# A two-layer graph network on one core: one setup block in place of three, narrower columns and fewer gathered groups in the first layer, x1's products ahead of its turns

## The chip, the cores and the metric

One core of one Trainium2 chip. The metric is the device time of one execution in microseconds (us), the median of three runs.

## What is computed

There are 6250 nodes with 128 features and 100,000 edges sorted by destination. The reference, cut to what matters:

```python
def sage(x, src, dst, W, b, R):
    agg = segment_sum(x[src], dst); deg = segment_sum(ones, dst)
    return (agg / maximum(deg, 1))[:, None] @ W + b + x @ R

h   = relu(sage(x, src, dst, W1, b1, R1))          # 128 -> 16
x1  = layernorm(x + sage(h, src, dst, W2, b2, R2)) # 16 -> 128
m   = gelu(layernorm(concat(x1[src], edge_attr) @ V1 + c1) * g1 + be1) @ V2 + c2
u   = gelu(layernorm(concat(x1, segment_sum(m, dst)) @ Wu + bu) * gu + beu)
out = layernorm(x1 + u + x1)
```

## The kernel before

The nodes lie in NT = 49 tiles of 128. The kernel goes through these stages, each in one or more blocks; a block ends when all its engines and DMAs have.

**Setup, three blocks.** The first (lines 159 to 350) loads destinations and weights, finds each group's (1024 edges) smallest destination `base0` and the place of each edge behind it, `rel0`, and folds the weights. Its first load, `dsti` (line 193), is of short pieces; the reductions, transposes and weights wait on it or stand behind it in DVE's order. The second block (lines 400 to 551) prepares columns. A column is 128 edges in a row; sorted, they span few nodes. For each column it makes `lo` (source mod 128) and `comp` (source // 128 times W, plus the destination's distance from the column's first node), and for each batch of B columns the first node, `bbase`, and the places of the rows, `pos`. POOL makes masks with a chain of fourteen selects (line 463) and then fills the first 64 partitions of `sums` (line 469); DVE casts, reduces, reads back products of PE. It also loads x into `x1s`, whole. The third block (lines 572 to 661) loads x again in seven chunks of seven tiles: PE turns them (line 607), ACT copies them to SBUF (lines 632, 633), PE multiplies by W1 and R1 (line 615), DVE splits the result into three bfloat16 parts (`split`, line 387), SP stores them to a table in DRAM (`tab_p`), ACT keeps a copy in SBUF (line 637, `table`).

**First layer, two passes** (`fast_pass`, lines 808 to 1000; once over products of x, once over h). The edges are shared between two ways of summing. The first NGA = 37 groups are *gathered*: POOL fetches rows of the table by indirect DMA, eight gathers of 128 rows per group (line 717, four row buffers, indices loaded by SP at line 826), DVE makes one-hot matrices of the destinations (line 963, two buffers), and PE multiplies (`sum_rows`, line 877). The other edges lie in 486 *columns*, 54 batches of B = 9, W = 14 nodes wide. DVE makes two one-hots per column, `lo_hot` (128 wide, line 934) and `comp_hot` (2*HB = 50*W = 700 wide, line 935), in six buffers; PE multiplies them (two products of 350 columns, line 894, three PSUM slots), which gives counts by source tile and node; ACT casts these to `counts` (line 926). When a batch is whole, PE multiplies counts by the 49 tiles of the table (`apply`, line 855, in seven parts, one behind each column from the third on). DVE makes `place` and copies the sums (lines 942, 944), PE brings them to the right nodes (`bring`, line 866), DVE adds them to `sums` (line 951). A group's product is added by the same line; the place in `sums` is read into a register of DVE first.

All of it is written out by hand for six batches and four groups; that body runs IT = 9 times, the first written separately, then in a loop of eight turns. At which batch a group's one-hots, product and add stand is in a dictionary:

```python
GROUP = {0: -1, 1: 0, 3: 1, 4: 2}          # batch in the body -> group
need(pool, f_sum, g - 3)                   # line 839: a gather waits for the sum 4 groups back
need(v, f_sum, g - 1)                      # line 962: one-hots wait for the sum 2 groups back
```

If a column, a batch or a group spans too many nodes, the flag `general` is set (lines 496 to 504), and after the fast pass both sums are formed again by a general path (lines 1675 to 1678, `sum_pass0`) from 98 gathered groups.

**Between the passes** (`hidden_stage`) h is formed; **x1** (`x1_stage`, lines 1113 to 1264) follows the second pass: in batches of four tiles, PE makes z (line 1144), DVE adds x and takes moments (lines 1183 to 1194, `front`), ACT takes the root, DVE the reciprocal (`invert`, lines 1201, 1203), POOL normalises (line 1232, then clears a stretch of `sums`, line 1236), PE turns the tile (line 1153), ACT copies it, PE makes the second layer's table (line 1163), ACT squares and DVE scales it (line 1210, `scale_table`), SP stores it. There are D = 3 buffers, and `front` of batch m waits for x1 of batch m - D (line 1181). The orders on PE and DVE:

```python
for m in range(NBT):        # PE
    turn(pe, m)
    if m + 2 < NBT: z_products(pe, m + 2)
    if m > 0: table_products(pe, m - 1)
for m in range(NBT + D):    # DVE: front(m), invert(m - 1), scale_table(m - D)
```

The second layer's edges (`sum_pass1`) and the update (`update_stage`) follow.

Of the kernel before, what the change touches and what calls it, by code (L numbers as in the profile page):

```python
# [34 lines left out]
P = 128  # L35
# [5 lines left out]
W = 14  # L41
B = 9
# [3 lines left out]
def gnn(nc, x, src, dst, ea, A, out):  # L46
# [28 lines left out]
    NGA = 37  # L75
    EA = NGA * GE
    NCOL = -(-(E - EA) // P)
    DUP = NCOL * P - (E - EA)
    NB = NCOL // B
    BR = P // B * B  # L80
    NBLK = -(-NCOL // BR)
    HI = NT + NT % 2
    HB = HI // 2 * W
    LB = BR // B
    IT = 9
    assert NCOL % B == 0 and NB == 6 * IT and NGA == 4 * IT + 1 and NBLK * BR <= 512
    assert DUP < P and HB <= 512 and B * W <= P

# [12 lines left out]
    with ctx:  # L101
# [47 lines left out]
        S = sb0("S", [TC, H0 + 1])  # L149
        WR1 = sb0("WR1", [C, 2 * H0])  # L150
# [7 lines left out]

        with ExitStack() as tmp:
            def ts_(name, shape, dt=f32):  # L160
                return tmp.enter_context(nc.sbuf_tensor(name, shape, dt))

            dsti = ts_("dsti", [P, NG * G], i32)
            dstf = ts_("dstf", [P, NG * G])
            iotai = ts_("iotai", [P, 2 * HB], i32)
            mins = ts_("mins", [P, NG])
            maxs = ts_("maxs", [P, NG])
            mm = ts_("mm", [NG, 2])
            basef = ts_("basef", [1, NG])
            spanf = ts_("spanf", [1, 1])  # L170
            ones = ts_("ones", [1, P])
            W1a = ts_("W1a", [C, H1])
            W1b = ts_("W1b", [P, H1])
            W2 = ts_("W2", [P, HH, C])
            Wub = ts_("Wub", [C, C])
            b2b = ts_("b2b", [P, C])
            W1c, b1c, buc = ts_("W1c", [C, H1]), ts_("b1c", [P, H1]), ts_("buc", [P, C])
            avg = ts_("avg", [P, P])
            stat = ts_("stat", [P, 6])
            tr = ts_("tr", [P, 7, P])  # L180
            tr2 = ts_("tr2", [P, HH, EC])
            s_dst, s_w, s_wc = sem("s_dst"), sem("s_w"), sem("s_wc")
            s_pool, s_id = sem("s_pool"), sem("s_id")
            s_v, s_zero, s_avg, s_fold = sem("s_v"), sem("s_zero"), sem("s_avg"), sem("s_fold")
            s_minmax, s_tmm, s_mm, s_row = sem("s_minmax"), sem("s_tmm"), sem("s_mm"), sem("s_row")
            s_rowsb, s_bb = sem("s_rowsb"), sem("s_bb")
            s_cent, s_tr, s_trsb, s_prod = sem("s_cent"), sem("s_tr"), sem("s_trsb"), sem("s_prod")

            with nc.Block() as block:
                @block.sync  # L190
                def _(sp):

                    sp.dma_start(dsti[:, 0:(NG - 1) * G].rearrange("p (g j) -> p g j", j=G),
                                 dst[0:(NG - 1) * GE].rearrange("(g p j) -> p g j", p=P, j=G)).then_inc(s_dst, 16)
                    sp.dma_start(dsti[:, (NG - 1) * G:], edges(dst[LAST:E])).then_inc(s_dst, 16)
                    sp.dma_start(W1a[:], A["L1_W1"][0:C, :]).then_inc(s_w, 16)
                    for q in range(P // EC):
                        sp.dma_start(W1b[q * EC:(q + 1) * EC, :], A["L1_W1"][C:C + EC, :]).then_inc(s_w, 16)
                    sp.dma_start(W2[:], A["L1_W2"].rearrange("(h p) c -> p h c", p=P)).then_inc(s_w, 16)
                    sp.dma_start(Wub[:], A["L1_Wu"][C:2 * C, :]).then_inc(s_w, 16)  # L200
                    sp.dma_start(Wua[:], A["L1_Wu"][0:C, :]).then_inc(s_w, 16)
                    for to, name in ((g1x[:, 0:H1], "L1_g1"), (b1c[:], "L1_b1"), (b2b[:], "L1_b2"),
                                     (buc[:], "L1_bu")):
                        sp.dma_start(to, A[name][None, :].broadcast_to((P, to.shape[1]))).then_inc(s_w, 16)

                    sp.dma_start(WR1[:, 0:H0], A["L0_W1"]).then_inc(s_wc, 16)
                    sp.dma_start(WR1[:, H0:2 * H0], A["L0_R1"]).then_inc(s_wc, 16)
                    for to, name in ((b1b, "L0_b1"), (be1b, "L1_be1"), (gub, "L1_gu"), (beub, "L1_beu")):
                        sp.dma_start(to[:], A[name][None, :].broadcast_to((P, to.shape[1]))).then_inc(s_wc, 16)
                    sp.wait_ge(s_zero, 1)  # L210
                    for k in range(PARTS):
                        sp.dma_start(SWR2[k * H0:(k + 1) * H0, :], A["L0_W2"]).then_inc(s_wc, 16)
                    sp.dma_start(SWR2[HZ:HZ + H0, :], A["L0_R2"]).then_inc(s_wc, 16)
                    sp.dma_start(SWR2[HZ + H0:KZ, :], A["L0_b2"][None, :]).then_inc(s_wc, 16)
                    sp.wait_ge(s_wc, (6 + PARTS + 2) * 16)

                @block.gpsimd
                def _(pool):
                    nc.gpsimd.iota(iotai[:], [[1, 2 * HB]], base=0, channel_multiplier=0)
                    nc.gpsimd.memset(SWR2[:], 0.0).then_inc(s_zero, 1)  # L220
                    nc.gpsimd.memset(ident[:], 0.0)
                    nc.gpsimd.memset(avg[:], 1.0 / C)
                    nc.gpsimd.memset(S[:], 0.0).then_inc(s_pool, 1)
                    pool.wait_ge(s_pool, 1)
                    nc.gpsimd.affine_select(out=ident[:], in_=ident[:], compare_op=ALU.not_equal, fill=1.0, base=0,
                                            pattern=[[-1, P]], channel_multiplier=1).then_inc(s_id, 1)
                    for k in range(PARTS):
                        nc.gpsimd.affine_select(out=S[:, 0:H0], in_=S[:, 0:H0], compare_op=ALU.not_equal,
                                                fill=1.0, base=-k * H0, pattern=[[-1, H0]],
                                                channel_multiplier=1).then_inc(s_pool, 1)  # L230
                        pool.wait_ge(s_pool, k + 2)
                    nc.gpsimd.affine_select(out=S[:, H0:H0 + 1], in_=S[:, H0:H0 + 1], compare_op=ALU.not_equal,
                                            fill=1.0, base=-ONE, pattern=[[-1, 1]],
                                            channel_multiplier=1).then_inc(s_pool, 1)

                @block.vector
                def _(v):
                    n = [0]

                    def link(ins):  # L240

                        n[0] += 1
                        ins.then_inc(s_v, 1)
                        v.wait_ge(s_v, n[0])

                    nc.vector.memset(epsb[:], EPS)
                    nc.vector.memset(halfs[:], -0.5)
# [1482 lines left out]
```

## Time and profile before

| | us |
|---|---|
| median of three runs (lowest, highest) | 2255.69 (2253.82, 2257.43) |
| the profiled execution | 2248.03 |
| its span | 2246.1 |
| PE busy | 1718.7 (77%) |
| DVE busy | 1705.4 (76%) |
| POOL busy | 1504.3 (67%) |
| ACT busy | 1256.4 (56%) |
| gathers of the first layer, from `tab_p` and `tab_h` | 303.5 and 302.9, 296 each |
| casts to `counts` | 649.9, 972 of them |
| granted clock of TensorE, mean | 0.873 of full speed |

The profile is of one execution; busy times are those in which an engine has at least one instruction under way. The "idle before" of a group is time in which its engine had nothing, put down to what ended it; "issue" means that the profile shows nothing it waited for. Starts are more to be trusted than durations where instructions overlap: the time from one start to the next is what an instruction costs its engine. The profiled execution's own time is the one to which sums of its durations are compared; it lies 7.66 us under the median.

### The profile page before, as it was taken

Reading aid. Unit: us, or ns where it says so; the run is one execution under the profiler, and the core shown is the slowest. Engines: PE = TensorE matmul, PEld = TensorE weight load, DVE = VectorE, ACT = ScalarE, POOL = GpSimd, SP = SyncE. Lnnn points to the kernel's source line nnn. Section 1 sums busy time; section 2 is a strip of 40 time slices with the busy share of each in tenths; the row PEclk is TensorE's granted clock in tenths of the full one; section 3 lists DMA queues with packets and bytes.
Section 4 is the critical chain, followed back from the end, with each engine's and each line's share of the span. In section 5 each row is a group of like instructions: output and inputs, shape, how many; then the busy total and the mean of one; then the engine's idle time right before and its main releaser. Section 6 shows DMA issues by size and latency. Waiting matters only on the chain. (4 is left out here: it accounts for less than half of the span.)

```text
span 2246.1 us, 52080 instructions
## 1 busy us (share of the span) xinstructions
PE 1718.7 (77%) x14546; PEld 1214.6 (54%) x14546; DVE 1705.4 (76%) x6154; ACT 1256.4 (56%) x1783; POOL 1504.3 (67%) x1520
## 2 busy tenths in 40 slices
PE   1567887886788788736588887788788887888796
PEld 1445554555455555535266665566566565656574
DVE  4357888883788789735388888888888888888846
ACT  0157888882888788713255454554544545545523
POOL 3047777773777777734577777777777777777625
PEclk9998999996899999957688888988988889888888
DMA  4211001000110000002444444444444444444301
GB/s 96 58 23 15 14 14 15 14 14 14 18 15 13 14 14 14 14 16 73 124 126 128 121 126 121 128 125 120 130 121 126 128 123 127 127 121 126 103 10 48
DMA packets 145365, 161.39 MB, mean 72 GB/s; under 512 B 74952, under 2 KB 118599, under 8 KB 145223
## 3 DMA queue, kind: packets, MB, share of 16 engines
q0 software_dynamic: 56576, 125.79, 22.2%
q1 hardware_dynamic: 88646, 34.21, 6.0%
q14 instruction: 116, 0.94, 0.1%
q8 instruction: 27, 0.44, 0.1%
HBM read 147.81 MB, written 12.06 MB: 71 GB/s over the span
## 5 line engine op out<-in xcount | busy, mean ns | idle before, releaser
L717 POOL DMA_INDIRECT rows<-tab_x,idx x784 | 781.2, 996 | 266.4 <-issue 232.8
L926 ACT CAST counts<-banks 128x700 bf16<-128x700 f32 x972 | 649.9, 796 | 121.9 <-PE banks L894 115.2
L894 PE MATMUL banks<-comp_hot,lo_hot 128*128 128x350 bf16 x1944 | 471.7, 331 | 121.8 <-DVE comp_hot L935 108.3
L717 POOL DMA_INDIRECT rows<-tab_p,idx x296 | 303.5, 1025 | 171.5 <-issue 88.7
L935 DVE TENSOR_SCALAR comp_hot<-wide,comp 128x700 bf16<-128x700 f16 x972 | 390.7, 402 | 8.6 <-issue 8.6
L1325 PE MATMUL banks<-WQ,eaT 32*128 32x289 f32 x1568 | 234.5, 499 | 188.6 <-DVE s L1415 187.2
L717 POOL DMA_INDIRECT rows<-tab_h,idx x296 | 302.9, 1023 | 95.4 <-issue 89.3
L1415 DVE TENSOR_TENSOR s<-rows,banks 128x578 f32<-128x578 f32 x392 | 280.7, 753 | 111.5 <-DMA rows<-tab_x,idx 83.8
L1429 DVE SCALAR_TENSOR_TENSOR hid<-s,rstd,be1b 128x256 f32<-128x256 f32 x784 | 340.9, 476 | 0.0
L1381 ACT ACTIVATE hid<-hid 128x1024 f32<-128x1024 f32 x196 | 207.2, 1057 | 176.9 <-DVE hid L1429 176.9
L855 PEld LDWEIGHTS bank<-table,counts 128*128 128x128 bf16 x5292 | 252.5, 99 | 92.4 <-ACT counts L926 2.6
L934 DVE TENSOR_SCALAR lo_hot<-iota,lo 128x128 bf16<-128x128 bf16 x972 | 260.9, 268 | 39.3 <-issue 32.0
L855 PE MATMUL bank<-table,counts 128*128 128x49 bf16 x5292 | 261.2, 187 | 2.4 <-ACT counts L926 2.4
L1325 PEld LDWEIGHTS banks<-WQ,eaT 32*128 32x128 f32 x1568 | 98.6, 198 | 283.6 <-DVE s L1415 269.6
L894 PEld LDWEIGHTS banks<-comp_hot,lo_hot 128*128 128x128 bf16 x1944 | 120.1, 98 | 230.5 <-DVE comp_hot L935 104.5
L1337 PE MATMUL bank<-hot,hid 128*128 128x128 f32 x1568 | 236.5, 324 | 0.8 <-ACT hid L1381 0.8
L1337 PEld LDWEIGHTS bank<-hot,hid 128*128 128x128 f32 x1568 | 234.7, 241 | 1.3 <-ACT hid L1381 1.0
L1368 ACT COPY eaT<-banks 128x256 f32<-128x256 f32 x98 | 36.5, 372 | 346.0 <-PE banks L1307 346.0
L1337 PE MATMUL banks<-hot,hid 128*128 128x128 f32 x1568 | 227.5, 316 | 2.3 <-ACT hid L1381 2.3
L1337 PEld LDWEIGHTS banks<-hot,hid 128*128 128x128 f32 x1568 | 225.2, 233 | 2.5 <-ACT hid L1381 2.5
L963 DVE TENSOR_SCALAR hot<-iota,rel 128x128 bf16<-128x128 bf16 x592 | 161.2, 277 | 12.6 <-issue 12.6
L1469 DVE TENSOR_SCALAR hot<-iota,rel 128x128 f32<-128x128 bf16 x784 | 164.7, 298 | 0.0
(253 smaller groups left out, 1808.9 us busy)
## 6 DMA issues: line engine op xcount, KB each, us to landing
ebuf<-in_edge_attr SPq DMA_DIRECT2D x98, 128.0 KB
rows<-tab_x,idx POOLq DMA_INDIRECT x784
tab_x<-n_tab SPq DMA_DIRECT2D x12, 578.0 KB, 3.7
rows<-tab_p,idx POOLq DMA_INDIRECT x296, 2.4
rows<-tab_h,idx POOLq DMA_INDIRECT x296, 2.4
out<-n_y SPq DMA_DIRECT2D x12, 256.0 KB, 2.3
idx<-in_src SPq DMA_DIRECT2D x172, 4.0 KB
n_xc<-in_x SPq DMA_DIRECT2D x6, 448.0 KB, 3.8
```

What stands on the lines that cost most here:

```text
L717: nc.gpsimd.indirect_dma_start(out=rows[u][:, j, :], out_offset=None, in_=table[:, :], in_offset=bass.IndirectOffsetOnAxis(ap=idx[u][:, j: ...
L855: last = nc.tensor.matmul(OUT[:, 0:TC], counts[s][:, a, :], table[:, a, 0:TC], start=a == 0, stop=a == NT - 1)
L894: last = nc.tensor.matmul(Z[slot][:, b * 512:b * 512 + HB], lo_hot[oh][:], comp_hot[oh][:, b * HB:(b + 1) * HB], start=True, stop=True)
L926: nc.scalar.copy(to.rearrange("p (b a) w -> p b a w", b=2), of.rearrange("p b (a w) -> p b a w", w=W)).then_inc(f_act, 1)
L934: nc.vector.tensor_scalar(lo_hot[slot][:], iota[:], lo[:, bass.ds(n, 1)], None, ALU.is_equal)
L935: nc.vector.tensor_scalar(comp_hot[slot][:], wide[:], comp[:, bass.ds(n, 1)], None, ALU.is_equal).then_inc(f_oh, 1)
L1325: nc.tensor.matmul(banks[QB[j % len(QB)]][:, 0:RW], eaT[u][q * EC:(q + 1) * EC, h, :], WQ[q * EC:(q + 1) * EC, :], start=True, stop=True). ...
L1337: last = nc.tensor.matmul(banks[AB[u]][:, h * WIN:(h + 1) * WIN], hid[u][:, j, h * P:(h + 1) * P], hot[u][:, j, :], start=j == 0, stop=j = ...
L1381: nc.scalar.activation(part, part, ACT.Gelu).then_inc(s_act, 1)
L1415: nc.vector.tensor_tensor(out=s[u][:, j:j + 2, :], in0=rows[u][:, j:j + 2, :], in1=pair[:, :, 0:RW], op=ALU.add).then_inc(s_s, 1)
L1429: last = nc.vector.scalar_tensor_tensor(out=hid[u][:, j, :], in0=s[u][:, j, 1:1 + H1], scalar=rstd[:, j:j + 1], in1=be1b[:], op0=ALU.mult, ...
L1469: last = nc.vector.tensor_scalar(hot[u][:, j, :], iota[:], rel[:, bass.ds(g * G + j, 1)], None, ALU.is_equal)
```

## The change

The three setup blocks become one. It loads destinations as rows of groups (4 KB pieces); SP issues these two, then the six loads of columns, then the weights. ACT issues W1, R1, b1 and x, in four parts, straight into `x1s`; the second load of x is gone. POOL makes fewer masks (the chain of fourteen selects is gone), casts `lo`, pads the table, then fills the first 64 partitions of `sums` and the padding of `counts`, which moves here from a block of its own. DVE computes `lo` and `hi` by bit operations ahead of PE's transposes, `comp` as well, and checks the column's width by a maximum alone. PE forms, in this order: rows, transposes of `relg`, rows of columns, transposes of `lof` and `dcf`, `pos`, the average of the weights, and then turns and products of x in batches of four tiles, with the weights' own transposes behind batch 3 and products behind batch 7. DVE splits in parts of 16 tiles straight into `table`; SP stores each.

In the first layer, W goes from 14 to 12 and B from 9 to 10, NGA from 37 to 31. 534 columns hold edges; six more are padding with `comp` = -1, so that there are 540 in 54 batches. The body has 18 batches and 10 groups and runs three times, the first written separately. Groups stand evenly, one every 18 columns: one-hots behind columns 18m to 18m + 7, the product of the group before behind column 18m + 8, its add behind 18m + 11. There are five buffers for rows, indices and one-hots; a gather and a group's one-hots wait for the sum five groups back. `apply` comes in eight parts.

In the x1 stage, z of batch m + 2 comes ahead of the turn of batch m; D is 4, and the scaling of the table stays three batches behind (LAG).

The diff, cut to its core:

```diff
-W = 14
-B = 9
+W = 12
+B = 10
-    NGA = 37
+    NGA = 31
     EA = NGA * GE
-    NCOL = -(-(E - EA) // P)
-    NB = NCOL // B
-    IT = 9
+    NREAL = -(-(E - EA) // P)
+    IT, QB, QG, RB = 3, 18, 10, 5
+    NB = IT * QB
+    NCOL = NB * B
...
+                    sp.dma_start(dgi[0:NG - 1, :], dst[0:(NG - 1) * GE].rearrange("(g e) -> g e", e=GE)).then_inc(s_dg, 16)
+                    sp.dma_start(dgi[NG - 1:NG, :], dst[LAST:E][None, :]).then_inc(s_dg, 16)
+                    for to, of in ((dcol, dst), (scol, src)):
...
+                    pool.wait_ge(s_lc, 1)
+                    pool.wait_ge(s_dup, 1)
+                    nc.gpsimd.tensor_copy(lof[:], loi[:]).then_inc(s_lof, 1)
+                    nc.gpsimd.memset(table[:, :, ONE + 1:TW], 0.0)
+                    nc.gpsimd.memset(table[:, :, ONE:ONE + 1], 1.0).then_inc(s_pad, 1)
+                    nc.gpsimd.memset(sums[0:HZ, 0:2, :], 0.0)
+                    for u in range(2):
+                        nc.gpsimd.memset(counts[u][:, :, B * W:P], 0.0)
...
+                    v.wait_ge(s_col, 16 * 6)
+                    nc.vector.tensor_copy(dcf[:], dcol[:])
+                    nc.vector.tensor_scalar(loi[:], scol[:], P - 1, None, ALU.bitwise_and).then_inc(s_lc, 1)
+                    link(nc.vector.tensor_scalar(hii[:], scol[:], P.bit_length() - 1, None, ALU.arith_shift_right))
...
+                    pe.wait_ge(s_posd, 1)
+                    pe.wait_ge(s_wr, 48)
+                    for m in range(NBT):
+                        turn(m)
+                        if m > 0:
+                            products(m - 1)
+                        if m == 3:
+                            pe.wait_ge(s_fold, 1)
...
-        GROUP = {0: -1, 1: 0, 3: 1, 4: 2}
+        STEP = QB * B // QG
+        HOT_AT = {STEP * m + j: (m, j) for m in range(QG) for j in range(G)}
+        SUM_AT = {STEP * m + G: m for m in range(QG)}
+        GADD_AT = {STEP * m + G + 3: m for m in range(QG)}
...
-                        need(pool, f_sum, g - 3)
+                        need(pool, f_sum, g - RB + 1)
...
-                        for q in range(6):
-                            t = 6 * i + q
+                        for q in range(QB):
+                            t = QB * i + q
...
-                D = 3
+                D, LAG = 4, 3
...
                         for m in range(NBT):
-                            turn(pe, m)
                             if m + 2 < NBT:
                                 z_products(pe, m + 2)
+                            turn(pe, m)
...
-            rows, idxs = some(4, "rows0_", [P, G, TW], bf16), some(4, "idx0_", [P, G], i32)
+            rows, idxs = some(RB, "rows0_", [P, G, TW], bf16), some(RB, "idx0_", [P, G], i32)
```

## Rows read from the trace of the kernel before

**Rows 1.** Busy time by stretch, us: engines, PE's granted clock, DMA share, GB/s
```profile
0.00:130.40 130.40, 51.75 (x214) 42.67 (x214) 48.24 (x135) 11.38 (x22) 19.66 (x37) 1.00 0.34 72
...
130.40:530.00 399.60, 316.52 (x4022) 204.17 (x4022) 328.87 (x1467) 325.62 (x486) 303.55 (x296) 0.93 0.10 14
...
567.50:965.50 398.00, 318.56 (x4022) 205.16 (x4022) 328.19 (x1467) 324.25 (x486) 302.94 (x296) 0.92 0.09 14
...
965.50:1086.00 120.50, 66.14 (x245) 51.16 (x245) 50.26 (x223) 34.23 (x125) 45.10 (x64) 0.70 0.18 61
```

**Rows 2.** Groups by line, 130.4 to 530 us: busy, mean ns of one | idle before
```profile
L717 POOL DMA_INDIRECT rows<-tab_p,idx x296 | 303.5, 1025 | 171.5 <-issue 88.7 <-DMA idx<-in_src 81.6 <-PE bank L877 1.2
...
L951 DVE TENSOR_TENSOR sums<-sums,bank 49x128 f32 x91 | 25.8, 283 | 36.7 <-PE bank L877 21.0 <-issue 9.1 <-PE bank L866 5.1
```

**Rows 3.** Order of time, POOL in the first pass: start us, us, instruction
```profile
300.66 0.94 POOL L717 DMA_INDIRECT rows<-tab_p,idx  x1 [0.30 <-issue]
```

**Rows 4.** Order of time, DVE in a dense stretch of the first pass
```profile
136.09 0.24 DVE L934 TENSOR_SCALAR lo_hot<-iota,lo 128x128 bf16<-128x128 bf16 x1
136.25 0.39 DVE L935 TENSOR_SCALAR comp_hot<-wide,comp 128x700 bf16<-128x700 f16 x1
136.56 0.48 DVE L963 TENSOR_SCALAR hot<-iota,rel 128x128 bf16<-128x128 bf16 x1
136.73 0.35 DVE L934 TENSOR_SCALAR lo_hot<-iota,lo 128x128 bf16<-128x128 bf16 x1
```

**Rows 5.** Waits of DVE, 130.4 to 530 us: us in total, times, longest
```profile
DVE sums L951 <- PE bank L877: 21.0, 7, 6.7
DVE lo_hot L934 <- issue: 14.6, 6, 2.6
DVE hot L963 <- issue: 12.6, 7, 2.1
...
DVE lo_hot L934 <- PE banks L894: 2.5, 1, 2.5
```

**Rows 6.** Order of time, ACT in a dense stretch of the first pass
```profile
149.09 3.33 ACT L926 CAST counts<-banks 128x700 bf16<-128x700 f32 x5 [0.27 <-PE banks L894]
```

**Rows 7.** Groups by line, 0 to 130 us
```profile
L615 PE MATMUL banks<-WR,n_xT 128*128 128x32 f32 x98 | 22.4, 403 | 7.8 <-ACT n_xT L633 7.8
...
L607 PE MATMUL banks<-ident,n_xc 128*128 128x128 f32 x49 | 12.2, 427 | 20.5 <-DMA n_xc<-in_x 20.5
...
L632 ACT COPY n_xT<-banks 128x512 f32<-128x512 f32 x7 | 4.1, 585 | 37.2 <-PE banks L607 37.2
...
L633 ACT COPY n_xT<-banks 128x384 f32<-128x384 f32 x7 | 3.4, 485 | 0.0
```

**Rows 8.** Order of time, column preparation
```profile
32.34 0.34 SPq L429 DMA_DIRECT2D c_dcol<-in_dst  x1
...
40.42 10.76 POOL L469 MEMSET sums<- 64x12800 f32 x1
...
41.96 9.50 DVE L477 CAST c_scf<-c_scol 126x512 f32<-126x512 int32 x1
...
73.67 0.25 DVE L533 TENSOR_SCALAR pos<-pos,c_within 126x56 f32<-126x56 f32 x1
```

**Rows 9.** Order of time, x1 stage
```profile
998.67 3.12 POOL L1232 TENSOR_SCALAR x1s<-n_u,n_off,n_rstd 128x128 f32<-128x128 f32 x4 [5.20 <-DVE n_rstd L1203]
...
1001.84 0.72 PEld L1153 LDWEIGHTS banks<-ident,x1s 128*128 128x128 f32 x4 [3.34 <-POOL x1s L1232]
...
1002.54 1.83 PEld L1144 LDWEIGHTS banks<-SWR,sums 81*128 81x128 f32 x8
...
1004.70 1.13 DVE L1183 SCALAR_TENSOR_TENSOR n_u<-banks,invdeg,x1s 128x128 f32<-128x128 f32 x4 [4.70 <-PE banks L1144]
...
1007.46 3.12 POOL L1232 TENSOR_SCALAR x1s<-n_u,n_off,n_rstd 128x128 f32<-128x128 f32 x4 [5.20 <-DVE n_rstd L1203]
...
1071.29 2.34 POOL L1232 TENSOR_SCALAR x1s<-n_u,n_off,n_rstd 128x128 f32<-128x128 f32 x3
```

More of the change, by code:

```diff
@@ L149, in gnn @@
         S = sb0("S", [TC, H0 + 1])
+        counts = [sb0(f"counts{u}", [P, HI, P], bf16) for u in range(2)]
         WR1 = sb0("WR1", [C, 2 * H0])
@@ L445, in _ @@
+                marks = [0]
+                @block.vector
+                def _(v):
                     n = [0]
@@ new lines, in _ @@
+                    nc.vector.scalar_tensor_tensor(out=within[:], in0=nsteps[:], scalar=-float(W), in1=pf[:], op0=ALU.mult,
+                                                   op1=ALU.add)
+                    link(nc.vector.scalar_tensor_tensor(out=rmod[:], in0=bno[:], scalar=-float(B), in1=pf[0:BR, :],
+                                                        op0=ALU.mult, op1=ALU.add))
+                    nc.vector.tensor_scalar(which[:], ciotaf[:], rmod[:], None, ALU.is_equal)
+                    for k in range(NBLK):
+                        last = nc.vector.tensor_scalar(starts[:, k, :], batch[:], cmin[:, k:k + 1], None, ALU.mult)
@@ new lines, in _ @@
+                    pe.wait_ge(s_lc, 2)
+                    for k in range(NBLK):
+                        to = banks[5][:, k * BR:(k + 1) * BR] if k < NBLK - 1 else banks[7][:, 0:BR]
+                        nc.tensor.transpose(to, lof[:, k, :], ident[0:BR, 0:BR])
+                        to = banks[6][:, k * BR:(k + 1) * BR] if k < NBLK - 1 else banks[7][:, P:P + BR]
+                        last = nc.tensor.transpose(to, dcf[:, k, :], ident[0:BR, 0:BR])
+                    last.then_inc(s_lcT, 1)
@@ new lines, in _ @@
+                    pe.wait_ge(s_cs, 1)
+                    pe.wait_ge(s_bb, 1)
+                    for k in range(NBLK):
+                        to = banks[0][0:B * W, 2 * P + k * LB:2 * P + (k + 1) * LB]
+                        nc.tensor.matmul(to, which[:, :, :].rearrange("r c w -> r (c w)"), starts[:, k, :], start=True,
+                                         stop=False)
+                        last = nc.tensor.matmul(to, nones[:, 0:B * W], bb[:, k * LB:(k + 1) * LB], start=False, stop=True)
@@ L616, in products @@
+                    def products(m):
+                        pe.wait_ge(s_xTsb, m + 1)
+                        b = BATCH * m // XB
+                        need(pe, s_tab, b - 1)
+                        for k, t in enumerate(tiles_in(m)):
+                            at = t % XB * 2 * H0
+                            last = nc.tensor.matmul(banks[PBANK[b % 2]][:, at:at + 2 * H0], xT[m % 3][:, k, :], WR1[:],
                                                     start=True, stop=True)
                         last.then_inc(s_p, 1)
-                    turn(0)
@@ L667, in gnn @@
+                    products(NBT - 1)
         s_idx = [sem(f"a_idx{u}") for u in range(2)]
@@ L1214, in _ @@
                     def _(v):
-                        for m in range(NBT + D):
+                        for m in range(NBT + LAG):
                             if m < NBT:
@@ L1679, in sum_edges @@
                 nc.end_all_ifs()
-            with nc.Block() as block:
-                @block.vector
-                def _(v):
-                    for s in range(2):
-                        nc.vector.memset(counts[s][:, :, B * W:P], 0.0)
             sum_edges(tab1, 0)
```

783 lines of the change are left out of this document (347 added, 436 removed).

## Prediction

> **What bounds the kernel now.** I read the busy shares by stretch first, then in each changed stretch the groups of instructions, the order of time and the waits. The stretches [rows 1]: setup, column preparation and first products take 130.4 us; the first pass over the edges 399.6 us; the second 398.0 us; the x1 stage, with the turnover ahead of it, 120.5 us. The stage between the passes, the second layer's edges and the update are not touched.
>
> In a pass no engine looks full: PE, DVE and ACT are busy for 317 to 329 of 399.6 us, POOL for 304 [rows 1]. But POOL's 296 gathers are busy 303.5 us and wait 88.7 us for nothing but their own issue, only 1.2 us for another engine [rows 2]: 393.4/296 = 1.33 us from gather to gather, from the first to the last; a quiet one takes 0.94 and 0.30 ahead of it [rows 3]. POOL is full. DVE is nearly full as well, in another way. In a dense stretch a lo_hot takes 0.16 us to the next start, a comp_hot 0.31, a group's hot 0.17 [rows 4]. So 486 columns x 0.47 = 228 us and 296 hots x 0.17 = 50 us. Of the 121 us left, 27 are waits "for issue" ahead of lo_hot (6 times) and hot (7 times) [rows 5]. These come once per turn of the loop: the body runs nine times, the first by itself, and so the loop goes back seven times; the seventh lo_hot gap, 2.5 us, is put down to PE. Together 29.7 us, or 4.2 us a turn. 21.0 us are sums that wait for PE's product with gathered rows [rows 5], i.e. for POOL. The other 70 us belong to 54 batches and 91 adds, 0.48 us per piece with all their small waits. ACT is third: 5 casts of 700 take 3.33 us in a dense stretch [rows 6], 0.67 us each, 324 us a pass.
>
> **The first layer's passes.** *Groups 37 to 31:* POOL does 248 gathers in place of 296: 48 x 1.33 = 64 us less, 330 us in all. *Columns 486 to 540, 14 to 12 wide:* comp_hot goes from 700 to 600 elements. By the same rows [rows 4] 572 elements more cost 0.15 us, so 100 fewer give 0.026: DVE 540 x (0.16 + 0.284) = 240 us, 12 us more. ACT: 512 to 384 elements is 585 to 485 ns [rows 7], 0.78 ns an element, so a cast is 0.67 - 0.08 = 0.59 us: 540 x 0.59 = 319 us; a price that falls with the whole size (0.57) gives 308. PE's products over 600 columns are fewer columns in total (324,000 against 340,200), and the 54 x 49 products with the table stay: nothing on PE, whose cover is the DVE's pace. *Hots:* 248 x 0.17 = 42 us, 8 less. *Batches and adds:* 54 + 85 pieces x 0.48 = 67 us. *Loop:* three bodies of 18 batches, one branch back: 4.2 us for 29.7. Nothing like these gaps appears in the two bodies ahead of the first branch back, so straight code costs nothing extra. *Rows in time:* a group is made every 18 columns and summed 18 columns later, with five buffers. The 18 columns take about 11.6 us of DVE time, a group 8 x 1.33 = 10.6 us of POOL's, so the rows are there; of the 21 us of late sums I keep 4.
>
> DVE: 240 + 42 + 67 + 4 + 4 = 357 us per pass. POOL's 330 and ACT's 319 now lie beside it. That is 399.6 + 398.0 - 714 = **84 us less**. Bounds: 343 (the waits among the pieces vanish too) and 380 (below).
>
> **The merged setup.** Before, three blocks follow each other. The second starts its loads at 32.3, its DVE work is released at 42.0, meets POOL's fill of sums (40.42, 10.76 us) and holds a cast for 9.5 us, and ends at 73.9 [rows 8]; the third, seven chunks of x, runs to 130.4 [rows 1]. After: (a) the index loads are issued at about 1 us behind two row loads, now beside x's 3.1 MB on ACT's queue; the old block took 9.6 us from first load to release [rows 8]; I take 12.5 us. (b) The old chain from the cast's end to pos is 22.4 us [rows 8]; some eight wide DVE passes and one trip through PE go from it, group rows and wider tiles come: 17 us. The fill of sums still stands on POOL, now behind lof and the table's pads, right beside the chain; a DVE copy or scalar operation that meets it is held as the cast was. Between 0 and 10.8 us; I take 8, since reductions can run meanwhile. pos is ready at 37.5. (c) Centring the weights and PE's average stand ahead of the x loop in PE's order: 5 us (estimate), 42.5. (d) PE then has 49 turns (12.2 us) and 98 product instructions (22.4 us) [rows 7], and the weights' own turns and products, about 5 us: 40 us, 82.5. ACT's copies (0.585 us per batch of four [rows 7]) and the splits lie beside it, a batch on PE being 2.8 us. (e) The last long split, its store and the barrier: 5.5 us. Total 88 us for 130.4: **42 us less**. Bounds: 78 (no hold) and 100 (x's load delays the indices, PE waits for fold and splits). The second load of x goes too; it cost 3 to 4 us a chunk and all of that was in the old loop.
>
> The Trainium skill (SBUF — State Buffer, Who interferes with whom) says that a DVE operation in a two-port mode and a GpSimd operation exclude each other for a whole instruction. By the cast's row the trace agrees. By that rule alone (b) would take the full 10.8 us, 3 us more.
>
> **The x1 stage.** One batch of four tiles is now a ring: POOL scales it (998.67), PE turns it (1001.84), PE makes z of the batch after next (1002.54, 1.83 us at the low clock), DVE can start there (1004.70 for the next batch), POOL again at 1007.46: 8.8 us; from there to the twelfth batch 8.1 us on average [rows 9]. With z ahead of the turn, DVE's front no longer waits for POOL. The turn and z, 2.9 us of the ring, leave it. What is left as longest: PE's own work per batch, 1.9 + 0.7 + 3.4 us at the low clock (mean granted clock 0.70 [rows 1], between 1.2 and 2.4 GHz), some 3.7 at the high one; the circle of table products, squares and scaling, about 5 to 6 us; POOL 3.7 us. I take 5.6 us, so 11 x 2.5 = **28 us less**. Bounds: 5.0 (34) and 6.6 (16). The fourth buffer keeps POOL's x1 three batches behind; without it the front would again wait.
>
> **Sum.** The profiled execution took 2248.03 us (span 2246.1). 2248 - 84 - 42 - 28 = 2094. It lies 7.7 us under the median of the runs, 2255.69, so against that **2102 us**.
>
> **Rivals.**
> 1. *Gathers grow dearer.* POOL's quiet pitch is about 1.25 us [rows 3] against 1.33 on average, with DVE idle for 18% of the pass. If the 0.08 comes from DVE holding the port, and DVE's idle share falls to 5%, it may grow 3.6 times: 1.54 us x 248 = 382 us a pass, as if POOL were still the bound. Then the passes give 34 us: 2152. For it: the chain of gathers is full already. Against: the excess is small though DVE is at 82%, and 0.08 also holds a few long outliers. Chance 0.10. The page named above has a rule to this end, that descriptors can't be written while DVE works in two-port mode; it would give this time, and no row here separates it.
> 2. *The gaps per turn are a price of code, not of the branch.* Then 18-batch bodies pay them inside, 29.7 us and more; with the late sums the passes take 385: 2158. Against it: no such gap in the first 108 columns. Chance 0.05.
> 3. *The setup gives less,* because x's load and the fill of sums both fall on the chain, or the x1 ring stays near 7 us: each costs 12 to 15 us, together 2129. Chance 0.15, and these may come singly, inside my range.
> 4. *The passes fall to DVE's bare floor,* 345, and the fill of sums holds nothing: 2102 - 24 - 10 = 2068. Chance 0.12.
> 5. *Slower.* The fast pass is right only while a column of 128 sorted edges spans at most 12 nodes. One wider column sets the flag general, and both passes are done again by the general path: 98 groups x 8 gathers x 1.33 us = 1040 us each, about 4180 us in all. It decides at one column whose largest dst is 12 above its smallest (14 before). With the reference's inputs, counted, the widest of 534 columns is 10 above, and batches start at most 78 nodes apart against 116 allowed. Chance 0.01.
>
> **The numbers.** The forecast (2080 to 2125) has 0.57. A measurement of this kernel tells 0.2% (4.5 us) from no change; even all lower ends together (38 + 30 + 16 = 84 us) are far beyond that. Faster 0.97, within 0.2% 0.01, slower 0.02 (rival 5, and what I can't name). The range takes in rivals 3 and 4 and most of 1: 2064 to 2150.
>
> **What would show it.** First lo_hot of the first pass at 88 us (78 to 100); a DVE copy beside POOL's fill of sums lasting several us. In each pass 357 us from first lo_hot to last add; DVE's waits "for issue" once or twice in place of 13; gathers 1.33 us apart and ended 20 us before the pass; comp_hot near 0.28 us apart from its follower, casts near 0.59. In the x1 stage POOL's starts 5.6 us apart and DVE's n_u no longer waiting for PE's z. Wrong: gathers 1.5 us apart and sums waiting for rows through the pass (rival 1), issue gaps inside bodies (rival 2), or any instruction of the general path (rival 5).

## The result, and the profile after

The changed kernel takes 2137.94 us (median of 4 runs, 2121.25 to 2140.01) against 2254.76 us for the kernel before on the same chip: ratio 0.9469, interval 0.9426 to 0.9511, 5.3% faster. The forecast was 2102 us in a range of 2064 to 2150; the result lies 12 us inside its upper end and outside the inner range of 2080 to 2125. The profiled execution of after is its fastest one, 2121.25 us (span 2119.2), 127 us under the one of before. The experiments below ran on three chips, on which the kernel before took 2251 to 2261 us; most are one run, so I read them by their stretches and not by their totals.

Busy time by stretch, after, columns as in [rows 1] (setup; first pass; second pass; x1 stage):
```profile
0.00:98.20 98.20, 31.81 (x226) 29.06 (x226) 39.53 (x105) 12.47 (x23) 18.43 (x29) 0.92 0.26 64
98.20:458.20 360.00, 307.81 (x4082) 206.73 (x4082) 327.80 (x1521) 314.21 (x540) 279.36 (x248) 0.97 0.10 14
494.10:856.00 361.90, 308.12 (x4082) 206.71 (x4082) 326.79 (x1521) 315.33 (x540) 281.10 (x248) 0.97 0.10 14
856.00:944.70 88.70, 57.36 (x245) 46.58 (x245) 50.74 (x222) 34.22 (x126) 45.26 (x64) 0.73 0.24 83
```
| stretch, us | before | forecast | after |
|---|---|---|---|
| setup | 130.4 | 88 | 98.2 |
| two passes | 797.6 | 714 | 721.9 |
| between the passes | 37.5 | 37.5 | 35.9 |
| turnover and x1 stage | 120.5 | 92.5 | 88.7 |
| second layer's edges and update | 1160 | 1160 | 1174.5 |

So the passes and the x1 stage came out within 8 and 4 us; the setup gave 10 us less than forecast, and the untouched rest was 14.5 us longer in this execution.

The groups of the first pass, after (98.2 to 458.2 us), which answer to [rows 2] and [rows 5]:
```profile
L648 POOL DMA_INDIRECT rows<-tab_p,idx x248 | 279.4, 1126 | 120.8 <-issue 75.3 <-DMA idx<-in_src 45.5
...
L874 DVE TENSOR_SCALAR lo_hot<-iota,lo 128x128 bf16<-128x128 bf16 x540 | 139.6, 258 | 6.5 <-PEq L240 3.1 <-issue 2.3 <-PE banks L835 1.0
L891 DVE TENSOR_TENSOR sums<-sums,bank 49x128 f32 x85 | 23.4, 275 | 21.6 <-PE bank L816 13.9 <-PE bank L805 7.2
```
DVE's waits "for issue", 27 us in [rows 5], are one of 2.3 us. A gather is now 1126 ns on average (1025 in [rows 2]); with 75.3/247 = 0.30 us ahead of each that is a pitch of 1.43 us, and 248 of them are 355 us: POOL is as full as before. Its last gather starts at 454.3 us, 3.5 us ahead of the last add; the prediction had the gathers end 20 us before the pass.

The setup after in order of time, DVE and POOL, which answers to [rows 8]:
```profile
27.52 0.69 DVE L390 CAST p_dgf<-p_dgi 98x1024 f32<-98x1024 int32 x1 [25.18 <-DMA p_dgi<-in_dst]
...
40.43 0.49 DVE L393 CAST p_dcf<-p_dcol 120x640 f32<-120x640 int32 x1 [10.97 <-DMA p_scol<-in_src]
...
42.98 10.90 POOL L319 MEMSET sums<- 64x12800 f32 x1
43.10 11.33 DVE L401 TENSOR_SCALAR p_relg<-p_dgf,p_gmin 98x1024 f32<-98x1024 f32 x1
```
The group rows arrive at 27.5 us and the columns at 40.4, against 12.5 in step (a) of the prediction. Then DVE's scalar operation stands beside POOL's fill for its whole length: (b) takes 27.3 us, to a pos at 67.7, in place of 25. (c) takes 5 us as forecast. (d), PE's loop over x, ends at 92.1 after 19.5 us in place of 40. The two misses, 28 us late and 20 us early, hide each other: that the setup came out within 10 us of the forecast is luck.

The x1 stage: POOL's L1165 starts at 869.02, and its twelfth batch at 928.28, 5.39 us per batch where [rows 9] gave 8.1 and the forecast 5.6.

### The profile page after: what moved, and what is told of

The parts are those of the page before. It is cut to its first block and busy times, and to the rows that moved or that the text cites. A ratio compares the mean times of both kernels' runs of the same rounds, so it can differ in the third digit from the quotient of the medians.

```text
span 2119.2 us, 51041 instructions
## 1 busy us (share of the span) xinstructions
PE 1676.8 (79%) x14678; PEld 1204.0 (57%) x14678; DVE 1693.2 (80%) x6232; ACT 1236.9 (58%) x1892; POOL 1460.4 (69%) x1416
## 5 line engine op out<-in xcount | busy, mean ns | idle before, releaser
L866 ACT CAST counts<-banks 128x600 bf16<-128x600 f32 x1080 | 629.5, 704 | 75.3 <-PE banks L835 71.9
L835 PE MATMUL banks<-comp_hot,lo_hot 128*128 128x300 bf16 x2160 | 463.3, 300 | 81.0 <-DVE comp_hot L875 62.7
L875 DVE TENSOR_SCALAR comp_hot<-wide,comp 128x600 bf16<-128x600 f16 x1080 | 399.7, 370 | 0.6
L648 POOL DMA_INDIRECT rows<-tab_p,idx x248 | 279.4, 1126 | 120.8 <-issue 75.3
L648 POOL DMA_INDIRECT rows<-tab_h,idx x248 | 281.1, 1133 | 81.3 <-issue 75.3
L874 DVE TENSOR_SCALAR lo_hot<-iota,lo 128x128 bf16<-128x128 bf16 x1080 | 280.4, 260 | 14.2 <-issue 5.3
L1270 PEld LDWEIGHTS banks<-hot,hid 128*128 128x128 f32 x1568 | 236.4, 242 | 1.2 <-ACT hid L1314 1.2
L1270 PE MATMUL bank<-hot,hid 128*128 128x128 f32 x1568 | 222.6, 311 | 2.4 <-ACT hid L1314 2.4
L1270 PEld LDWEIGHTS bank<-hot,hid 128*128 128x128 f32 x1568 | 220.0, 228 | 3.3 <-ACT hid L1314 2.6
L1253 PE MATMUL bank<-iota 128*128 128x512 bf16 x588 | 147.1, 387 | 0.0
```

The lines of the kernel that those rows point to most:

```text
L648: nc.gpsimd.indirect_dma_start(out=rows[u][:, j, :], out_offset=None, in_=table[:, :], in_offset=bass.IndirectOffsetOnAxis(ap=idx[u][:, j: ...
L835: last = nc.tensor.matmul(Z[slot][:, b * 512:b * 512 + HB], lo_hot[oh][:], comp_hot[oh][:, b * HB:(b + 1) * HB], start=True, stop=True)
L866: nc.scalar.copy(to.rearrange("p (b a) w -> p b a w", b=2), of.rearrange("p b (a w) -> p b a w", w=W)).then_inc(f_act, 1)
L874: nc.vector.tensor_scalar(lo_hot[slot][:], iota[:], lo[:, bass.ds(n, 1)], None, ALU.is_equal)
L875: nc.vector.tensor_scalar(comp_hot[slot][:], wide[:], comp[:, bass.ds(n, 1)], None, ALU.is_equal).then_inc(f_oh, 1)
L1270: last = nc.tensor.matmul(banks[AB[u]][:, h * WIN:(h + 1) * WIN], hid[u][:, j, h * P:(h + 1) * P], hot[u][:, j, :], start=j == 0, stop=j = ...
```

## Why the indices were late

The DMA share and GB/s (last two columns) of after in steps of 4 us, and SP's queue:
```profile
0.00:4.00 4.00, 0.00 (x0) 0.00 (x0) 1.00 (x7) 0.55 (x2) 2.96 (x19) 1.00 0.09 15
4.00:8.00 4.00, 0.00 (x0) 0.00 (x0) 0.00 (x0) 0.00 (x0) 0.66 (x4) 1.00 1.02 265
...
12.00:16.00 4.00, 0.00 (x0) 0.00 (x0) 0.00 (x0) 0.00 (x0) 0.00 (x0) 1.00 0.85 259
16.00:20.00 4.00, 0.00 (x0) 0.00 (x0) 0.00 (x0) 0.00 (x0) 0.00 (x0) 1.00 0.07 26
```
```profile
0.80 0.34 SPq L243 DMA_DIRECT2D p_dgi<-in_dst  x1
1.20 3.92 SPq L244 DMA_DIRECT2D p_dgi<-in_dst  x1
5.16 0.35 SPq L246 DMA_DIRECT2D p_dcol<-in_dst  x1
5.56 8.83 SPq L249 DMA_DIRECT2D p_dcol<-in_dst  x1
14.43 11.69 SPq L252 DMA_DIRECT2D p_dcol<-in_dst  x1
```
An issue that takes 0.35 us when the queue is free is held for 8.83 and 11.69 us. My first theory was that x's 3.1 MB on the other queue takes the engines.

**Experiment 1**, x's loads held:
```diff
                     act.wait_ge(s_pad, 1)
+                    act.wait_ge(s_dg, 32)
+                    act.wait_ge(s_col, 16 * 6)
```


> The changed kernel with one edit: the loads of x on ACT's queue wait until the group and column indices have landed. Theory (x's 3.1 MB on the other queue takes the DMA engines from the index loads, whose columns were ready at 40.4 us): the columns are ready at about 15 us, x follows until about 27, and the first lo_hot of the first pass starts near 75 us in place of 98.2. Rival (the index loads are slow by themselves, many short rows): columns ready at 35 us or later, x's arrival then delays the products, first lo_hot at 98 to 105 us.

One run: 2098.14 us. Columns at 27.30 us in place of 40.4, first lo_hot at 84.2. So x costs the columns 13 us; but they still need 27 us with the engines to themselves, so the theory was half the truth. What they do meanwhile stands in the 4-us steps of experiment 3 below, which has the same loads:
```profile
8.00:12.00 4.00, 0.00 (x0) 0.00 (x0) 0.00 (x0) 0.00 (x0) 0.00 (x0) 1.00 0.06 26
12.00:16.00 4.00, 0.00 (x0) 0.00 (x0) 0.00 (x0) 0.00 (x0) 0.00 (x0) 1.00 0.06 27
```
0.06 is one engine of 16. The load of the group rows has 97 rows of 4096 bytes: 397,312 bytes at 27 GB/s are 14.7 us, and the rows were there at 18.8. The Trainium skill (DMA: Bandwidth & Descriptors, Why a DMA increments its semaphore by 16 and not by 1) says that a transfer's engines are the largest number up to 16 that divides the slowest dimension of both its sides; 97 is a prime. The two issues held for 8.83 and 11.69 us as changed took 4.72 and 5.78 in experiment 1, with x away.

**Experiments 8 and 9**, 96 rows and one row, without and with x held:
```diff
-                    sp.dma_start(dgi[0:NG - 1, :], dst[0:(NG - 1) * GE].rearrange("(g e) -> g e", e=GE)).then_inc(s_dg, 16)
+                    sp.dma_start(dgi[0:96, :], dst[0:96 * GE].rearrange("(g e) -> g e", e=GE)).then_inc(s_dg, 16)
+                    sp.dma_start(dgi[96:NG - 1, :],
+                                 dst[96 * GE:(NG - 1) * GE].rearrange("(g e) -> g e", e=GE)).then_inc(s_dg, 16)
```


> The changed kernel with one edit: the load of 97 group rows (4 KB each, 388 KB) is cut into one of 96 rows and one of a single row; x stays on ACT's queue beside it. Theory (a load of 97 rows, a number that can't be dealt out evenly, goes through one of the 16 DMA engines: with x held away, 4 to 20 us showed 0.06 to 0.07 of the engines busy and 26 GB/s): the rows land at about 10 to 14 us in place of 27.5, and SP's queue is no longer held; columns ready at 20 to 25 us, first lo_hot near 82 us (75 to 88). Rival (x's load alone makes the index loads late): the rows still land after 22 us and the first lo_hot stays above 93.

> Both: 96 rows and 1 row, and x held until the indices are in. Theory (the one-engine load was all that made the indices late with x away): rows landed at 6 to 8 us, columns at 9 to 12 us, x in by 25 us, first lo_hot at 68 to 75 us if PE's loop over x runs at the high clock, at 82 to 85 if at the low one. Rival (the queue's own handling of many rows is slow): columns still later than 18 us.

The rows are there at 5.4 us in both. Columns, us: 40.4 as changed, 27.3 with x held, 25.7 with 96 rows, 13.8 with both. The row load costs 13.5 to 14.7 us and x's load 11.9 to 13.1, whatever the other does: two causes that add. In both experiments SP's issues of `p_dcol`, held before, take 0.34 to 0.36 us each; experiment 9:
```profile
1.90 0.35 SPq L248 DMA_DIRECT2D p_dcol<-in_dst  x1
2.29 0.34 SPq L251 DMA_DIRECT2D p_dcol<-in_dst  x1
```
This trace agrees with the rule of the Trainium skill: 0.06 of the engines with 97 rows, 0.46 in the first 4 us with 96. Experiment 9 took 2080.18 us in one run, first lo_hot at 70.7; its columns, at 13.8, were a little later than the 9 to 12 expected. Experiment 8 took 2126.80, and its first lo_hot at 98.8 had gained nothing: its columns and its pos (52.9) were 15 us early, but the loop over x ran at PE's low clock. More on that below.

## The fill of the sums

**Experiment 2**, the fill moved behind DVE's fold of the weights, and **experiment 3**, with x held too:
```diff
+                    pool.wait_ge(s_fold, 1)
                     nc.gpsimd.memset(sums[0:HZ, 0:2, :], 0.0)
```


> The changed kernel with one edit: POOL fills the sums only after DVE has folded the weights. Theory (the fill of 10.9 us holds the DVE scalar operation of 11.3 us that starts beside it, so that the chain from columns to positions grows by 10): that operation takes under 1.5 us, the chain from columns to positions about 17 us in place of 27.5, first lo_hot at 88 to 90 us. Rival (the operation was waiting for data or the chain's other work fills the time): it stays above 20 us; or the hold moves to the split of the products and the first lo_hot stays within 3 us of 98.2.

> Both edits, x held until the indices are in, and the fill of sums after the fold of the weights. Theory: the gains add, first lo_hot near 65 us, whole kernel about 30 us (1.4%) below the changed kernel, ratio to before near 0.933. Rival: the one hides the other (the chain then waits for x instead, or the fill meets the splits), first lo_hot at 80 us or later, gain under 18 us.

DVE and POOL in experiment 2, order of time:
```profile
43.09 0.75 DVE L402 TENSOR_SCALAR p_relg<-p_dgf,p_gmin 98x1024 f32<-98x1024 f32 x1
...
56.22 0.28 DVE L454 TENSOR_SCALAR pos<-banks,p_within 120x60 f32<-120x60 f32 x1 [2.98 <-PE banks L540]
...
69.92 0.42 DVE L362 TENSOR_TENSOR p_r<-banks,table 128x256 f32<-128x256 f32 x1
70.45 3.23 DVE L365 CAST table<-p_r 128x256 bf16<-128x256 f32 x1
```
The hold is shown: the same operation takes 0.75 us, and pos is ready 11.5 us earlier. At its new place the fill holds the cast from SBUF that meets it (3.23, elsewhere 0.29) and lets the tensor-tensor operation ahead of it through (0.42). The fill ends at 73.5 us, the held cast at 73.7. The Trainium skill (SBUF — State Buffer, Who interferes with whom) says that the exclusion lasts for a whole instruction; the 11.33 us beside a fill of 10.90 agree. Yet the first lo_hot came at 96.7, 1.5 us earlier than as changed, and experiment 3 (2102.12 us, ratio 0.9332, 0.929 to 0.9375) had it at 90.3, 6 us later than experiment 1, though its pos was 10 us earlier. My expectation for both failed at the loop over x, not at the hold.

## PE's clock in the loop over x

The loop has the same instructions on PE in every kernel with the new setup: 12 full batches and one tile of turns and products. Stretches within it, PEclk third from last; experiment 3, then 1, then 5, whose code up to the pass is that of the changed kernel:
```profile
50.00:85.00 35.00, 34.60 (x168) 34.24 (x166) 7.70 (x24) 7.29 (x13) 11.50 (x3) 0.50 0.10 15
```
```profile
60.00:80.00 20.00, 18.30 (x163) 17.97 (x161) 7.76 (x23) 7.06 (x13) 0.00 (x0) 0.93 0.18 28
```
```profile
75.00:93.00 18.00, 18.00 (x90) 18.00 (x89) 3.26 (x8) 3.90 (x7) 0.00 (x0) 0.50 0.10 15
93.00:108.00 15.00, 14.86 (x72) 14.72 (x72) 3.15 (x11) 2.61 (x5) 0.00 (x0) 0.50 0.11 17
```
and the changed kernel itself in the same stretches:
```profile
62.00:75.00 13.00, 8.67 (x34) 7.92 (x35) 6.94 (x38) 0.79 (x2) 0.00 (x0) 0.50 0.00 1
75.00:93.00 18.00, 17.32 (x160) 17.21 (x159) 6.70 (x20) 6.52 (x12) 0.00 (x0) 1.00 0.20 31
```
In 18 us PE does 160 matmuls at the high level (1.00, 2.4 GHz) and 90 at the low one (0.50, 1.2 GHz); the whole loop takes 19.5 to 19.6 us in the profiles of after and of experiments 1 and 9, and 35 us in those of experiments 3, 4, 5, 8, 10 and 11. Two lie between, and show the level moving inside the loop: experiment 7 (23.7 us, low for the first 10) and experiment 2 (29.5 us), which rose and fell again:
```profile
61.40:73.40 12.00, 11.45 (x96) 11.12 (x95) 5.38 (x8) 4.69 (x8) 10.63 (x1) 0.91 0.01 1
73.40:90.90 17.50, 15.28 (x73) 15.22 (x73) 4.99 (x15) 2.61 (x5) 1.02 (x3) 0.51 0.20 30
```
That accounts for the missed expectations. The loop of experiment 2 began 11.4 us earlier than the one of after and took 10 us longer; that of experiment 3 began 9.1 us earlier than in experiment 1 and took 15.3 us longer; that of experiment 8 began 14.7 us earlier than in after and took 15.4 us longer. Ahead of the loop PE works in short spells on the setup's small products, and the clock fell to 0.50 at about 62 us in the changed kernel. It came back to 1.00 after about 2 us of loop in the profile of after, and in six others it stayed at 0.50 through 35 us of nearly uninterrupted work (34.6 of 35.0 us busy in experiment 3). Five profiles have the same code up to the first lo_hot: after 98.2 us, experiment 7 102.2, experiments 4, 11 and 5 112.2, 112.5 and 113.6. So the code doesn't settle it; what does, no run shows. The loop's level would explain why the profiled execution of after lies 16.7 us under its median, since a loop at the low level alone costs 14 to 15 us; the other executions were not profiled, so this is not shown.

## What bounds a pass now

**Experiment 4**, half of the gathers left out, and **experiment 5**, seven of eight hots left out:
```diff
-        def gather(table, rows, u, w, idx, s_rows):
+        def gather(table, rows, u, w, idx, s_rows, n=G):
...
-            for j in range(G):
+            for j in range(n):
                 nc.gpsimd.indirect_dma_start(
...
-                        gather(tab_dram, rows, u, TW, idxs, f_rows)
+                        gather(tab_dram, rows, u, TW, idxs, f_rows, 4)
...
-                    last = nc.tensor.matmul(NODE[0:TC, 0:WIN], rows[u][:, j, 0:TC], hot[u][:, j, :],
+                    last = nc.tensor.matmul(NODE[0:TC, 0:WIN], rows[u][:, j % 4, 0:TC], hot[u][:, j, :],
```


> The changed kernel with 4 of the 8 gathers of every group left out in the first layer's passes (PE multiplies the four sets of gathered rows twice, so the gathered part of the sums is not the reference's; all other work stays). It shows what a pass takes when POOL does not bound it. If DVE's pieces are the floor as I priced them: 345 to 350 us per pass in place of 359.9 and 361.8. If the pass is bound by POOL alone and DVE's own work is shorter: under 335. If neither matters and the pass is bound by PE or ACT: 358 to 362.

```diff
-                    last = nc.vector.tensor_scalar(hot[u][:, j, :], iota[:], rel0[:, bass.ds(g * G + j, 1)],
-                                                   None, ALU.is_equal)
                     if j == G - 1:
-                        last.then_inc(f_hot, 1)
+                        nc.vector.tensor_scalar(hot[u][:, j, :], iota[:], rel0[:, bass.ds(g * G + j, 1)],
+                                                None, ALU.is_equal).then_inc(f_hot, 1)
```


> The changed kernel with 7 of the 8 group one-hots on DVE left out (217 of 248 a pass; PE uses the eighth for all, so the gathered part of the sums is not the reference's). It takes about 217 x 0.17 = 37 us of DVE's work from a pass. Theory (POOL's gathers bind at 1.43 us each beside a dense DVE): the pass ends within 12 us of 360, at 348 to 358, with the gathers at 1.38 to 1.43 us. Rival A (DVE alone binds and the gathers stretch only because they wait behind it): the pass falls by 30 us or more, to 325 to 330, and the pitch of the gathers to 1.31 or less. Rival B (the gather's pitch follows DVE's busy share): in between, pass at 335 to 345.

From the first lo_hot's start to the last add's, us: 359.6 and 361.5 as changed; 346.1 and 345.2 with half of the gathers; 349.6 and 352.6 with 37 us less on DVE. POOL's gathers in experiment 5's first pass, by line in order of time (ns min/median/max, first and last start; then what it waited for, us and times):
```profile
L648 POOL DMA_INDIRECT rows<-tab_p,idx x248: 943/962/2299, 115.9 to 459.6; - x124
its engine sat idle before it (us, times) until:
  issue: 75.0, 246
```
(459.6 - 115.9)/247 = 1.39 us. So DVE's floor is 346 us, where rival 4 of the prediction had 345 and its sum 357. POOL's chain of gathers is 345 us (248 x 1.39) beside a lighter DVE and 355 beside the full one, and some 5 us of the pass lie ahead of its first gather and behind its last. Relief on one engine alone gives 9 to 16 us a pass and then meets the other. Taking 37 us from DVE gave 10: POOL binds. The pitch of the gathers moved part of the way with DVE's load, a little of rival B. DVE's busy share alone doesn't set it: in experiment 4 DVE is busy for 94% of the pass, and a gather takes 1087 ns, less than the 1126 beside 91% in the changed kernel.

**Experiment 6**, the kernel before with three bodies per turn of the loop, all else as before:
```diff
+        def thrice(eng):
+            def run(body):
+                for r in range(3):
+                    body(r)
+                with eng.Fori(1, IT // 3) as k:
+                    for r in range(3):
+                        body(3 * k + r)
+            return run
...
-                    @each(v, IT)
+                    @thrice(v)
```


> The kernel before with one edit: in the first layer's passes each engine's loop has three copies of the six-batch body and so goes back once in place of seven times; 37 groups, 486 columns of 14 nodes as before. Theory (each turn of the loop costs DVE 4.2 us, but POOL's 296 gathers fill the pass): DVE's waits for issue fall from 13 (27 us) to 1 or 2 (under 5 us), while the pass stays at 393 to 399 us and DVE waits for the sums of rows instead. Rival A (the turns were on the path): the pass falls by 20 us or more, to 370 to 378. Rival B (the gaps are a price of code and come again inside the long body): the waits for issue keep their 20 us or more.

2280.46 us in one run, where the kernel before took 2251.32 on that chip; DVE and POOL in the first pass (131 to 530 us):
```profile
L944 DVE TENSOR_SCALAR lo_hot<-iota,lo 128x128 bf16<-128x128 bf16 x485 | 127.5, 263 | 3.0 <-issue 2.9
...
L961 DVE TENSOR_TENSOR sums<-sums,bank 49x128 f32 x89 | 24.9, 280 | 65.4 <-PE bank L887 49.1 <-PE bank L876 13.9 <-issue 1.9
...
L727 POOL DMA_INDIRECT rows<-tab_p,idx x291 | 309.0, 1062 | 170.1 <-issue 87.8 <-DMA idx<-in_src 81.7 <-PE bank L887 0.6
```
The gaps per turn go (they were the branch's, not the code's), and DVE gives all of it back in waits for the rows' sums: 49.1 us for 21.0 in [rows 5], 55.9 to the end of the pass. The pass, first lo_hot to last add, grew from 398.8 to 408.6 us, which I had not expected: the gathers start from 132.9 to 535.6 us, a pitch of 1.365 for 1.33. The same gathers are 37 ns dearer each in the first pass and 25 in the second (1048 for 1023). Why is open: DVE's busy share even fell, from 82% to 80%, and only the places of its pauses changed. In the change the 27 us of pauses saved per pass were no gain by themselves; they made room for 54 more columns, and the gain came from 48 gathers less.

## The x1 stage

**Experiment 7**, the turn of batch m again ahead of the z products of batch m + 2, and **experiment 11**, D = 3 in place of 4 with the new order:
```diff
-                            if m + 2 < NBT:
-                                z_products(pe, m + 2)
                             turn(pe, m)
+                            if m + 2 < NBT:
+                                z_products(pe, m + 2)
```


> The changed kernel with the x1 stage's order on PE put back (turn of a batch ahead of the z products two batches later), the fourth set of buffers kept. Theory (POOL, turn, z, DVE's front form the ring, and the order alone opens it): POOL's starts 7 us or more apart again, the stage 20 to 30 us longer, about 112 us in place of 88.7. Rival (the fourth set of buffers is what matters, or both are needed): starts stay at 5.4 to 6 us and the stage under 95.

> The changed kernel with three sets of x1 buffers in place of four, the new order on PE kept (z ahead of the turn). Theory (the order opens the ring, and the fourth set is what lets POOL fall three batches behind): POOL's starts at 6 to 7.5 us a batch, stage 5 to 20 us longer. Rival (order alone is enough): starts at 5.4 to 5.7 as with four sets, the stage within 3 us of 88.7.

From POOL's first scaling to its last batch: 62.9 us as changed, 92.9 with the old order (93.0 in the kernel before; 2153.93 us in all), 57.4 with three sets (2129.22 us); the other kernels with four sets and the new order lie between 57.3 and 62.6. The order is the whole gain. The fourth set gives nothing; my expectation for experiment 11 failed.

## A version that beats both

**Experiment 10**: 96 rows and one, x held, and ACT fills the sums while it has nothing to do:
```diff
-                    nc.gpsimd.memset(sums[0:HZ, 0:2, :], 0.0)
...
+                    act.wait_ge(s_nil, 1)
+                    for h in range(2):
+                        nc.scalar.copy(sums[0:HZ, h, :], nil[:, 0:1].broadcast_to((HZ, SUMW)))
                     act.wait_ge(s_pad, 1)
```


> 96 rows and 1 row, x held until the indices are in, and the fill of the sums done by ACT (two copies of a zero, ahead of x's loads) in place of POOL. Theory (POOL's fill held DVE's scalar operation of 11.3 us; ACT's does not hold DVE): that operation takes under 1.5 us, positions ready at 29 to 31 us in place of 40; x's loads start 0 to 2 us later than before; PE's loop over x can't start before x is in, at 33 to 38 us; first lo_hot at 58 to 62 us with the loop at the high clock, 72 to 76 at the low one; whole kernel 2065 to 2085 us, ratio to before 0.918 to 0.926. Rival (the time comes back as a wait for x or as low clock): first lo_hot stays above 68 us and the time within 5 us of 2080.

2085.66 us (2066.27 to 2099.46, 6 runs), ratio to before 0.9225 (0.9168 to 0.9281), where the change has 0.9469. ACT and DVE, order of time:
```profile
3.52 10.95 ACT L333 COPY sums<-p_nil 64x6400 f32<-64x6400 f32 x2
...
5.17 0.69 DVE L398 CAST p_dgf<-p_dgi 98x1024 f32<-98x1024 int32 x1 [2.81 <-DMA p_dgi<-in_dst]
...
16.37 1.00 DVE L409 TENSOR_SCALAR p_relg<-p_dgf,p_gmin 98x1024 f32<-98x1024 f32 x1
...
30.61 0.28 DVE L461 TENSOR_SCALAR pos<-banks,p_within 120x60 f32<-120x60 f32 x1 [3.85 <-PE banks L547]
```
ACT's fill didn't hold the cast that stood beside it: 0.69 us, as in the changed kernel, where nothing stood beside it. The scalar operation started 1.9 us after that fill had ended; whether ACT's fill would hold it, this run can't show. pos is ready at 30.6 us for 67.7. The first lo_hot came at 76.5, with the loop at the low clock from end to end; the expectation for that was 72 to 76. Against experiment 9, POOL's fill in place (pos at 40.0), the move of the fill gave 9.4 us at pos; a gain in the whole kernel isn't shown, since experiment 9 took 2080.18 us in its one run, with the loop at the high clock. The runs spread over 33 us, more than the loop's clock alone can make; those of the kernel before on that chip spread over 30.

## Why the prediction was right, and where not

- **Passes** (forecast 84 us less, measured 76). The small prices stand: the branch costs one gap, a cast came at 0.58 us (314.2 us for 540) for 0.59 and comp_hot at 0.28 to 0.29 for 0.284. The term that was mis-sized is POOL's: "48 x 1.33 = 64 us less, 330 us in all". Each gather costs 1.43, so 355. That is rival 1's effect at half its size (1.54): it grew by 0.10, not by 0.21, and it took the lead over DVE. That DVE holds the port against POOL, rival 1's cause, isn't shown; experiment 5 shows only that less work on DVE makes the gathers cheaper. The step on rows in time ("of the 21 us of late sums I keep 4") failed with it: DVE waited 13.9 us for them. So the 357 us forecast for a pass and the 360 to 362 measured agree in part by luck: DVE's floor was 11 us lower than its sum, and POOL's chain 25 us longer.
- **Setup** (42 less, measured 32 in the profile, and 17 to 28 in the four other profiles of the same code). Two errors of opposite sign brought the profile near the forecast. Step (a) failed: "I take 12.5 us", measured 40.4. It priced the loads by the old block's 9.6 us and saw neither the 97 rows on one engine nor x's share. In (b) the hold was the full 10.9 us where I took 8; without it the chain is 16 us (experiment 2), as the 17 forecast. Step (d), 40 us, holds at the low clock (35 measured); the profile of after had 19.5 at the high one. I priced it from [rows 7], where a product's matmul takes 403 ns; it takes 386 in experiment 3, at the low level, and 270 in after (a turn's: 427, 427 and 303). So the loop of before ran at the low level, though the clock column of [rows 1] reads 1.00 there, and I missed that the step had two prices.
- **x1 stage** (28 less, measured 32). The ring was read rightly, 5.4 us a batch for 5.6. The sentence on the fourth buffer was wrong.
- **Rival 3** happened in its first half: x's load and the fill both fell on the chain, 12 and 11 us.
- **The rest.** The untouched stages took 14.5 us more than in the profile of before. From POOL's last scaling in the x1 stage to the end of the span it is 1181 to 1200 us in the eleven profiles with the changed kernel's code there, 1172 in the profile of before, and 1184 in experiment 6, which has the code of before there. The old code too spans 12 us between its two profiles; where the rest comes from is open, and no part of the change is shown to cause it.
- **The total** of 2137.94 lies 36 us over the forecast: by these profiles, setup at the clock of three of the five 24, passes 8, the rest 16 (1188 for 1172) less the 7.7 that the forecast had added for before, less 4 for the x1 stage and 2 between the passes: 34.

## What to carry to other kernels

Before moving loads into one block, check each load's row count: here 97 rows, a prime, made the loads behind them 14 us late, and cutting one row off cured it. When a fill on POOL would stand beside a DVE chain of casts and scalar operations, move it in time or to another engine (here ACT, ahead of the chain). And when one engine's pauses are removed, ask at once which other engine was full: here only fewer gathers paid.

## What the runs showed that I had not expected

- One transfer of 97 rows kept to one DMA engine (share 0.06, 26 to 27 GB/s) and held SP's issues behind it, for 4.7 and 5.8 us with x's load held away and for 8.8 and 11.7 beside it; behind 96 rows they took 0.35.
- PE's granted clock stayed at 0.50 through 35 us of nearly uninterrupted matmuls and rose after 2 us in another execution of the same code; 14 to 15 us of the kernel's time hang on it.
- A gather on POOL cost 1025 ns beside a DVE busy for 82% of the pass with pauses at each turn, 1062 beside the same DVE work without the pauses (80%), 1126 in the changed kernel (91%), and 1087 there with half of the gathers (94%). So it is not DVE's busy share by itself; which of DVE's forms makes it dearer was not tried.
- POOL's fill held DVE's cast and its tensor-scalar operation on SBUF, and let tensor-tensor operations through; ACT's copy of the same size didn't hold the one cast that stood beside it.
